# Two chained convolutions with group normalisation: source statistics of three images on ScalarE, group sums on 64x64 parts of TensorE, one bank with its output rows turned

## The chip, the cores and the metric

The kernel runs on one core of a Trainium2 chip. The metric is the device time of one execution. Three timed runs of the kernel before gave 215.18, 215.45 and 215.84 us; the median is 215.45 us. The engines are named as in the profile: PE (TensorE, matmuls; PEld are its weight loads), DVE (VectorE), ACT (ScalarE), POOL (GpSimd) and SP (SyncE, which here issues all transfers).

## The reference

The input x is 8 images of 32 channels, 128 x 128, fp32. Two layers follow each other:

```python
# _gn: 16 groups of two channels, mean and variance over the group, (v - m) / sqrt(s + eps)
x = x + _L0_conv_ref(_gn(x), L0_conv_weight, L0_conv_bias, 1, 1)
x = x + _L1_conv_ref(_gn(x), L1_conv_weight, L1_conv_bias)
```

Layer 1 is an ordinary 3 x 3 convolution with padding 1. Layer 0 is computed in the reference by FFT of the image padded to 256 x 256, and the crop that it takes from the full result,

```python
sh = (fft_H - out_h) // 2
sw = (fft_W - out_w) // 2
out = sp[:, :, sh:sh + out_h, sw:sw + out_w]
```

covers mostly padding: only one corner of the output, some 68 x 68 pixels, gets anything but the bias, and it comes from the opposite corner of the image.

## The kernel before

The host lays an image out in cells of 2 x 2 pixels: the 128 partitions are 2 x 2 pixel positions times 32 channels, and a partition holds 65 x 65 cells (the image with its padding). A 3 x 3 convolution is then a sum over 2 x 2 shifts of the cell grid of 128 x 128 matrices (the weights in Toeplitz form), many of whose blocks are zero. The kernel therefore works TensorE as four tiles of 64 x 64. `product` (L993 to L1021) issues a step as two matmuls on two tiles; the two tiles of a step are a tile set (two of the four, one per row half), and work for different tile sets alternates in the stream so that all four tiles run. A job is one chunk of one convolution of one image; it has two turns, `delta` 0 (four taps) and 1 (two taps), each on one tile set, and accumulates in one of seven PSUM banks. A job's `shift` swaps the tile sets of its turns, and with them the two row halves of its output in the bank; whoever reads the bank has to put that right. For the second convolution the store does (`store`, L531 and L532 write the halves crosswise), for the first convolution all shifts were 0.

The first convolution has three jobs per image (34 x 34 cells: chunks of 12, 11 and 11 rows, `L0_ROWS`), the second eight (8 rows of 64 cells). An operand is either fp32 as it is (`whole`: images 0 to 2 in the first, image 0 in the second convolution, by `WHOLE`), or split in two fp16 halves, high and low, and then each tap takes three products (`PRODUCTS`: high x high, high x low, low x high).

The steps for an image n, with the names that the profile shows:

- `load` on SP, in four pieces of rows (`PIECES`), into one of five buffers `x`.
- `stat` on DVE (L598): eleven `bn_stats` on rectangles of x; `src` (L602): their aggregation into mean and variance of each partition (`mvs`).
- `mom` turns variance into the second moment (L463, L470; L466 to L470 for the second norm). It is on DVE for image 0, on POOL for the others.
- `sums` on PE (`group_sums`, L935 to L943): a 128 x 128 fp32 matmul with `group` adds over the partitions of a group, two columns (mean and second moment). For the second norm of images 1 to 7 a second one with `ones` (L942) adds the second moments over all partitions.
- `copy` (L737 on ACT, L637 on DVE for image 0) takes the group values out of PSUM; `means`, `rstd` on POOL (L480 to L501; DVE for image 0).
- first convolution: `op0` on DVE (L655 to L661) makes the fp32 operand; for split images `d0` (L750) and `hi0` (L758) on ACT, `edges` on POOL and `lo0` on DVE (L689) instead.
- `add` on DVE (L614) adds the bank to the region of x; `rstat` (L630) and `region` (L602) take the statistics again there; then the second `mom`, `sums`, `copy`.
- second convolution: `pad1` (L698, L700), and either `op1` (L668, image 0) or `d1` (L765), `hi1` (L773) on ACT and `lo1` (L706) on DVE.
- `top` on ACT (L743) takes the square root of the sum over all partitions, `power` on DVE (L682) makes a power of two of it, `guard` and `fold` on POOL fit the weights to the image with it, `wscale` (L716) on DVE scales them.
- `evict` on ACT (L784, L787) empties a bank of the second convolution into `stage`, `store` on SP writes it out. The identity of the reference's residual sum is folded into the weights.

`wsum` (L949) is a sum over partitions for the weights' scale. Filler products on zeros (`keep_warm`, L953) stand where PE would wait long.

What sets the order: `work_order` simulates the engines once, at build time, with a cost for every step (`TIME`), due times counted back from the jobs (`FIRST`, `MARGIN`, `STRETCH`, `SOONER`) and rules for which step may go first (`PATIENCE`, `RANK`, `LEAD`). The result is one fixed list per engine; each engine works through its list in order and waits by semaphore.

## Time and profile before

| | before |
|---|---|
| median of three runs | 215.45 us |
| profiled execution, and its span | 215.36 us, 213.6 us |
| PE busy | 206.9 us (97%) |
| DVE busy, instructions | 141.4 us (66%), 300 |
| ACT busy, instructions | 123.8 us (58%), 156 |
| POOL busy | 99.6 us (47%) |
| transfers | 35.18 MB, 320 to 410 GB/s in most of the first 31 us |
| PE clock granted | 0.996 of 2.4 GHz |

The span reaches from the first to the last instruction; the device time has some more around it. A busy PE says little here: matmuls are pipelined, and a matmul's record lasts longer than the array's time for it, so that stalls of a few tenths of a microsecond vanish in the busy time. Where PE loses time is read from the starts of consecutive matmuls. An fp32 matmul has two records (and two in the counts), an fp16 one has one. The chain of waits tells which engine's work the end stands on at each moment.

### The profile page before, as it was taken

The page shows a single profiled execution, that of the slowest core. Times are in us where ns is not written, and L with a number is a line of the kernel's source. Part 1 is how long each engine was busy: PE and PEld are TensorE (multiplying, and loading weights), DVE is VectorE, ACT ScalarE, POOL GpSimd, SP SyncE. Part 2 cuts the span into 40 slices and gives each one's busy share as a digit, 9 for nine tenths or more (in the row PEclk, how much of TensorE's full clock was granted, in tenths as well). Part 3 has the DMA queues.
Part 4 walks back from the last instruction along what each step waited for, and adds up shares of the span by engine and source line. Part 5 has one row for each costly group of instructions (what it writes and reads, how often), then busy time and mean ns, then how long its engine had stood idle before and what let it go on. Part 6 is the DMA issues. An engine that isn't in the chain of part 4 may idle for free.

```text
span 213.6 us, 7498 instructions
## 1 busy us (share of the span) xinstructions
PE 206.9 (97%) x3099; PEld 126.3 (59%) x3099; DVE 141.4 (66%) x300; ACT 123.8 (58%) x156; POOL 99.6 (47%) x332
## 2 busy tenths in 40 slices
PE   7999999999999999999999999999999999999991
PEld 2445447535533776675656787776677785555550
DVE  2887889959997698968888878453774664162000
ACT  2001000033178956968897578878896887797322
POOL 6012401353873474758785775187637634600000
PEclk9999999999999999999999999999999999999998
DMA  6989990004032788860694433721360436436337
GB/s 232 412 302 387 403 392 22 0 2 101 0 103 49 277 277 284 315 211 6 249 311 114 159 75 98 199 61 47 101 201 0 103 101 199 101 98 199 101 98 196
DMA packets 12369, 35.18 MB, mean 165 GB/s; under 512 B 2288, under 2 KB 2544, under 8 KB 12336
## 3 DMA queue, kind: packets, MB, share of 16 engines
q1 hardware_dynamic: 12336, 34.71, 50.3%
q8 instruction: 24, 0.39, 0.7%
q14 instruction: 9, 0.07, 0.1%
HBM read 17.93 MB, written 16.78 MB: 162 GB/s over the span
## 4 chain that ended last, share of the span: by engine, by line
PE 86%; SPq 5%; issue 3%; DMA 3%; ACTq 0%; POOL 0%; ACT 0%
PE acc L1017 81%; DMA x<-x 3%; PE acc L953 2%; SPq L514 2%; PE psg L940 2%; SPq L531 1%; PE psg L942 1%; ACTq L384 0%; SPq L543 0%; PE psg L949 0%; SPq L541 0%; SPq L532 0%; SPq L540 0%; SPq L533 0%; SPq L539 0%
## 5 line engine op out<-in xcount | busy, mean ns | idle before, releaser
L1017 PE MATMUL acc<-lo,w_hi 64*64 64x512 f16 x672 | 79.3, 379 | 0.0
L1017 PE MATMUL acc<-hi,w_hi 64*64 64x512 f16 x672 | 77.6, 379 | 0.0
L1017 PE MATMUL acc<-hi,w_lo 64*64 64x512 f16 x672 | 77.0, 379 | 0.0
L787 ACT ACTIVATE stage<-acc,out_bias,unscale 128x512 f32<-128x512 f32 x56 | 42.1, 772 | 23.5 <-PE acc L1017 23.3
L706 DVE SCALAR_TENSOR_TENSOR lo<-x,rstd,hi 128x1040 f16<-128x1040 f32 (+1 forms) x28 | 36.5, 1307 | 22.2 <-ACT hi L773 22.1
L598 DVE BATCH_NORM_STATS2 bn<-x 128x6 f32<-128x374 f32 (+6 forms) x88 | 43.5, 546 | 5.4 <-DMA x<-x 5.1
L1017 PEld LDWEIGHTS acc<-hi,w_hi 64*64 64x64 f16 x672 | 33.5, 107 | 11.8
L1017 PEld LDWEIGHTS acc<-lo,w_hi 64*64 64x64 f16 x672 | 33.7, 107 | 11.4
L1017 PEld LDWEIGHTS acc<-hi,w_lo 64*64 64x64 f16 x672 | 33.1, 107 | 11.8
L1017 PE MATMUL acc<-hl,w_hi 64*64 64x374 f16 (+1 forms) x360 | 38.1, 328 | 0.0
L765 ACT ACTIVATE x<-x,neg_mean 128x1040 f32<-128x1040 f32 (+1 forms) x28 | 32.5, 1169 | 4.1 <-DVE x L700 4.1
L773 ACT ACTIVATE hi<-x,rstd 128x1040 f16<-128x1040 f32 (+1 forms) x28 | 32.7, 1173 | 0.8 <-POOL rstd L501 0.6
L1017 PE MATMUL acc<-x,w_whole 64*64 64x512 f32 x192 | 26.7, 594 | 0.0
L1017 PE MATMUL acc<-op,w_base 64*64 64x374 f32 (+1 forms) x216 | 24.3, 486 | 0.6 <-issue 0.6
L953 PE MATMUL acc<-zeros 128*128 128x512 bf16 x85 | 21.8, 419 | 1.2 <-DVE zeros L721 1.2
L1017 PEld LDWEIGHTS acc<-hl,w_hi 64*64 64x64 f16 x360 | 19.1, 106 | 5.2 <-issue 0.6
L1017 PE MATMUL acc<-hl,w_lo 64*64 64x374 f16 (+1 forms) x180 | 20.1, 327 | 0.0
L1017 PEld LDWEIGHTS acc<-op,w_base 64*64 64x64 f32 x216 | 13.5, 132 | 8.4 <-issue 4.1
L737 ACT ACTIVATE grouped<-psg 128x2 f32<-128x2 f32 x14 | 2.4, 169 | 27.6 <-PE psg L940 25.5
L953 PEld LDWEIGHTS acc<-zeros 128*128 128x128 bf16 x85 | 8.9, 108 | 12.9 <-issue 4.3
L614 DVE SCALAR_TENSOR_TENSOR x<-acc,unscale,x 128x374 f32<-128x374 f32 (+1 forms) x15 | 9.3, 617 | 9.5 <-PE acc L1017 9.5
L1017 PEld LDWEIGHTS acc<-x,w_whole 64*64 64x64 f32 x192 | 8.7, 132 | 9.5 <-issue 8.3
(119 smaller groups left out, 210.9 us busy)
## 6 DMA issues: line engine op xcount, KB each, us to landing
out<-stage SPq DMA_DIRECT2D x39, 256.0 KB, 3.1
x<-x SPq DMA_DIRECT2D x8, 715.0 KB, 7.2
x<-x SPq DMA_DIRECT2D x8, 552.5 KB, 9.3
x<-x SPq DMA_DIRECT2D x8, 455.0 KB, 8.0
out<-stage SPq DMA_DIRECT2D x7, 512.0 KB, 2.6
x<-x SPq DMA_DIRECT2D x8, 390.0 KB, 5.3
out<-stage SPq DMA_DIRECT2D x22, 128.0 KB, 2.4
w_base<-w SPq DMA_DIRECT2D x1, 256.0 KB, 9.3
```

The lines of the kernel that those rows point to most:

```text
L514: sp.dma_start(xs[n % XB][:, r0:r1, :].rearrange("p y x -> p (y x)"), x[n, :, r0 * SIDE:r1 * SIDE]).then_inc(x_in[n % XB][q], 16)
L531: sp.dma_start(unit[H * a:H * a + H, k, :], ident[H * a:H * a + H, col:col + Q]).then_inc(small_in, 16)
L598: done(nc.vector.bn_stats(bn[n % XB][:, k, :], xs[n % XB][:, r0:r0 + rows, c0:c0 + cols]))
L614: nc.vector.scalar_tensor_tensor(area, psum, FFT_SCALE if whole(0, n) else unscale0[:, 0:1], area, ALU.mult, ALU.add).then_inc(added, 1)
L706: nc.vector.scalar_tensor_tensor(lo1[n % 2][:, r0:r0 + rows, :], xs[n % XB][:, r0:r0 + rows, :], rstd[1][n][:, 0:1], hi1[n % 2][:, r0:r0 + ...
L737: nc.scalar.activation(grouped[kind][n][:], psg[:, 2 * kind:2 * kind + 2], ACT.Identity, scale=PAD_K).then_inc(copied[kind], 1)
L765: nc.scalar.activation(area, area, ACT.Identity, bias=neg_mean[1][n][:, 0:1]).then_inc(d1_ready, 1)
L773: nc.scalar.activation(hi1[n % 2][:, r0:r0 + rows, :], xs[n % XB][:, r0:r0 + rows, :], ACT.Identity, scale=rstd[1][n][:, 0:1]).then_inc(hi ...
L787: nc.scalar.activation(to, acc[:, bank, :], ACT.Identity, bias=out_bias[n][:, 0:1], scale=unscale1[n][:, 0:1]).then_inc(evicted, 1)
L940: ins = nc.tensor.matmul(psg[:, 2 * kind:2 * kind + 2], group[:], mvs[kind][n][:], start=True, stop=True)
L953: nc.tensor.matmul(acc[:, BANKS - 1, :], zeros[:, 0:P], zeros[:], start=True, stop=True)
L1017: mm = nc.tensor.matmul(acc[H * j:H * j + H, turn.bank, 0:rows * cols].rearrange("p (y x) -> p y x", x=cols), w[lanes, col:col + H], rhs[l ...
```

## The change

Named by what it does:

- Images 1 to 3 (`SUMMED`) have no `bn_stats` on the source. ACT reads each of three rectangles (`RECTS`) twice, once with identity and once with square, and hands out the sum along the row (`accum_out`); what it writes besides goes to `hi1` and `lo1` as waste. POOL makes count, mean and rest of it for each rectangle (`triples`), in the form in which the aggregation takes them, and DVE's aggregation waits for that. It also serves the second norm, together with the three `rstat` entries.
- Group sums of images 1 to 7 are two halves of two 64 x 64 matmuls, each half on one tile set. The second half adds to the first and waits for it. The order puts it 400 ns later, with products of the convolution between them where there are any.
- The sum over all partitions (L942), `top` (L743) and the square root are gone. DVE takes the largest group value instead (`transpose`, `tensor_reduce`), and the power of two comes from that; the constants of `guard` follow.
- The second chunk of image 0's first convolution has shift 1 (`SHIFTS_FIRST`), so its rows are turned in its bank, and DVE adds it in two instructions on 64 partitions each, with a wait between them.
- Image 2's first convolution is split in fp16 halves (`WHOLE` is (2, 1)).
- The planner's numbers are others, and a sum now takes time from both tile sets in it (`SUM_TIME`), so the order is new on all engines. Image 2's loads are ahead of the small constants and of the second weights.

```diff
+SUMMED = (1, 2, 3)
+RECTS = [(34, 31, 0, SIDE), (0, 34, REG, SIDE - REG), (0, 34, 0, REG)]
...
-SHIFTS_FIRST = (0, 0, 0)
+SHIFTS_FIRST = (0, 1, 0)
...
-WHOLE = (3, 1)
+WHOLE = (2, 1)
...
-FIRST, MARGIN = 43.35, 653.7
+FIRST, MARGIN = 27.51, 783.4
+SUM_TIME = 200.0
...
-        for k, (r0, rows, c0, cols, q) in enumerate(STATS):
+        if n in SUMMED:
+            for r, (r0, rows, _, cols) in enumerate(RECTS):
+                item(n, ("sum", n, r), "act", 2 * TIME["sum"] + 2 * 0.84 * rows * cols, *[("load", n, q) for q in ((0, 1) if r0 == 0 else (2, 3))])
+            item(n, ("triples", n), "pool", TIME["triples"], *[("sum", n, r) for r in range(len(RECTS))], ("rects",),
+                 *after(("triples",), n, SUMMED[0]))
+        for k, (r0, rows, c0, cols, q) in enumerate(STATS if n not in SUMMED else []):
...
+                what, *args = name
                 rounds.append((start, -1, name, 0))
-                what, *args = name
-                reader = ("scale", *args) if what == "wsum" else ("top" if args[0] and not whole(1, args[1]) else "copy", *args[1 if args[0] and not whole(1, args[1]) else 0:])
+                if by_halves(name):
+                    rounds.append((start + REST, -1, name, 1))
+                for d in range(2):
+                    sets[d] = max(sets[d], start) + SUM_TIME
+                reader = ("scale" if what == "wsum" else "copy", *args)
...
-                nc.vector.bn_aggr(mvs[kind][n][:], bn[n % XB][:].rearrange("p k s -> p (k s)")).then_inc(aggregated[kind], 1)
+                of = bn[n % XB][:].rearrange("p k s -> p (k s)")
+                if n in SUMMED:
+                    dve.wait_ge(tripled, SUMMED.index(n) + 1)
+                    of = of[:, 6 * N0:6 * N0 + 9] if kind == 0 else of[:, 0:6 * N0 + 6]
+                nc.vector.bn_aggr(mvs[kind][n][:], of).then_inc(aggregated[kind], 1)
...
-                nc.vector.scalar_tensor_tensor(area, psum, FFT_SCALE if whole(0, n) else unscale0[:, 0:1], area, ALU.mult,
-                                               ALU.add).then_inc(added, 1)
+                factor = FFT_SCALE if whole(0, n) else unscale0[:, 0:1]
+                if shift_of_first(n, k):
+                    step(nc.vector.scalar_tensor_tensor(area[0:H], psum[H:P], factor, area[0:H], ALU.mult, ALU.add))
+                    nc.vector.scalar_tensor_tensor(area[H:P], psum[0:H], factor, area[H:P], ALU.mult, ALU.add).then_inc(added, 1)
+                else:
+                    nc.vector.scalar_tensor_tensor(area, psum, factor, area, ALU.mult, ALU.add).then_inc(added, 1)
...
+                dve.wait_ge(copied[1], n + 1)
+                step(nc.vector.transpose(spread[:], grouped[1][n][:, 1:2].to_broadcast([P, Q])))
+                step(nc.vector.tensor_reduce(most[:], spread[:], AXIS.X, ALU.max))
+                nc.vector.tensor_scalar(power[n][:].bitcast(I32), most[:].bitcast(I32), 1, EXPONENT, ALU.logical_shift_right,
                                         ALU.bitwise_and).then_inc(power_ready, 1)
+                dve.wait_ge(power_ready, n + 1 - WHOLE[1])
...
-            def top_of(n):
-
-                act.wait_ge(copied[1], n + 1)
-                nc.scalar.activation(top[n][:], psg[:, 4:5], ACT.Sqrt, scale=4.0 * PAD_K).then_inc(topped, 1)
+            def source_sums(n, r):
+
+                r0, rows, c0, cols = RECTS[r]
+                for q in ((0, 1) if r0 == 0 else (2, 3)):
+                    act.wait_ge(x_in[n % XB][q], 16 * (n // XB + 1))
+                if n - 2 in SUMMED:
+                    act.wait_ge(summed, 2 * len(RECTS) * (SUMMED.index(n - 2) + 1))
+                for k, (way, waste) in enumerate(((ACT.Identity, hi1), (ACT.Square, lo1))):
+                    nc.scalar.activation(waste[n % 2][:, r0:r0 + rows, c0:c0 + cols].bitcast(BF16), xs[n % XB][:, r0:r0 + rows, c0:c0 + cols], way,
+                                         accum_out=sums_of[n][:, k, r:r + 1]).then_inc(summed, 1)
...
+                act.wait_ge(summed, 2 * len(RECTS) * len(SUMMED))
...
-            nc.scalar.activation(top[0][:], zeros[:, 0:1], ACT.Sqrt)
+            nc.scalar.activation(table_in[:], zeros[:, 0:1], ACT.Identity)
...
+            def of_rects():
+                for r, (_, rows, _, cols) in enumerate(RECTS):
+                    done(nc.gpsimd.memset(rect_of[:, r:r + 1], 1.0 / (rows * cols)))
+                    for n in SUMMED:
+                        done(nc.gpsimd.memset(triples_of(n)[:, r:r + 1, 0], float(rows * cols)))
...
+            def triples_of(n):
+            def triples(n):
+                k = SUMMED.index(n)
+                pool.wait_ge(summed, 2 * len(RECTS) * (k + 1))
+                total, squares, mean, rest = sums_of[n][:, 0, :], sums_of[n][:, 1, :], triples_of(n)[:, :, 1], triples_of(n)[:, :, 2]
+                done(nc.gpsimd.tensor_tensor(mean, total, rect_of[:], ALU.mult))
+                done(nc.gpsimd.tensor_tensor(rect_part[:], total, mean, ALU.mult))
+                nc.gpsimd.tensor_tensor(rest, squares, rect_part[:], ALU.subtract).then_inc(tripled, 1)
+                pool.wait_ge(tripled, k + 1)
...
-                done(nc.gpsimd.tensor_scalar(limit[:], power[n][:], bound[:, 1:2], None, ALU.max))
+                done(nc.gpsimd.tensor_scalar(limit[:], power[n][:], HALF_BIAS, least[:, 0:1], ALU.mult, ALU.max))
...
-            def group_sums(kind, n):
-                pe.wait_ge(moments[kind], n + 1)
-                pe.wait_ge(group_in, 16)
-                sums_free()
-                sums_written.append(("sums", kind, n))
-                ins = nc.tensor.matmul(psg[:, 2 * kind:2 * kind + 2], group[:], mvs[kind][n][:], start=True, stop=True)
-                if kind and not whole(1, n):
-                    ins = nc.tensor.matmul(psg[:, 4:5], ones[:], mvs[kind][n][:, 1:2], start=True, stop=True)
-                ins.then_inc(sums[kind], 1)
+            def group_sums(kind, n, half):
+
+                to, moving = psg[:, 2 * kind:2 * kind + 2], mvs[kind][n]
+                if half == 0:
+                    pe.wait_ge(moments[kind], n + 1)
+                    pe.wait_ge(group_in, 16)
+                    sums_free()
+                    sums_written.append(("sums", kind, n))
+                if not by_halves(("sums", kind, n)):
+                    nc.tensor.matmul(to, group[:], moving[:], start=True, stop=True).then_inc(sums[kind], 2)
+                    return
+                if half == 1:
+                    pe.wait_ge(halves_summed[kind], 2 * (n + 1 - EARLY))
+                for j in range(2):
+                    lanes, outs = slice(H * (j ^ half), H * (j ^ half) + H), slice(H * j, H * j + H)
+                    nc.tensor.matmul(to[outs, :], group[lanes, outs], moving[lanes, :], start=half == 0,
+                                     stop=half == 1).then_inc(sums[kind] if half else halves_summed[kind], 1)
```

The order, at three places. DVE, from the end of image 0's first operand (`op_0`) on, before (`mvs_1` is image 1's aggregate, the additions are image 0's):

```order
L661 MEMSET op_0 32x9
L598 BN_STATS bn<-x 128x6 x4
L602 BN_AGGR mvs_1<-bn 128x2
L598 BN_STATS bn<-x 128x6 x2
L614 SCALAR_TENSOR_TENSOR x<-acc,x 128x12x34
L614 SCALAR_TENSOR_TENSOR x<-acc,x 128x11x34
L624 MEMSET x 64x34
L625 MEMSET x 32x11
L626 MEMSET x 32x12
L630 BN_STATS bn<-x 128x6
```

and now:

```order
L705 MEMSET op_0 32x9
L604 TENSOR_REDUCE w_max<-w_base 128x1
L611 TENSOR_SCALAR bound<-psg 128x1
L613 TENSOR_SCALAR bound<-bound 128x1
L615 RECIPROCAL part<-bound 128x1
L617 TENSOR_SCALAR part<-part 128x1
L619 TENSOR_SCALAR scale<-part 128x1
L621 TENSOR_SCALAR unscale<-bound 128x1
L642 BN_AGGR mvs_1<-bn 128x2
L659 SCALAR_TENSOR_TENSOR x<-acc,x 128x12x34
L656 SCALAR_TENSOR_TENSOR x<-acc,x 64x11x34
L657 SCALAR_TENSOR_TENSOR x<-acc,x 64x11x34
L659 SCALAR_TENSOR_TENSOR x<-acc,x 128x11x34
```

The statistics of images 1 and 2 are gone from there, the first weight scale has come in, and the aggregation of image 1 stands directly ahead of image 0's additions.

ACT, from its start, before (`grouped_1` is the copy of image 1's group values, `stage` an eviction):

```order
L800 ACT_TABLE_LOAD
L800 ACTIVATE top<-zeros 128x1
L797 ACTIVATE w_whole<-w_base 128x512
L737 ACTIVATE grouped_1<-psg 128x2
L737 ACTIVATE grouped_2<-psg 128x2
L784 ACTIVATE stage<-acc,out_bias 128x512
L792 ACTIVATE w_hi<-w_base,scale 128x512
```

and now (`sums_of` are the handed-out sums, of image 1, then image 2):

```order
L855 ACT_TABLE_LOAD
L855 ACTIVATE root_table<-zeros 128x1
L796 ACTIVATE hi_1,sums_of<-x 128x34x34
L796 ACTIVATE lo_1,sums_of<-x 128x34x34
L796 ACTIVATE hi_1,sums_of<-x 128x2015
L796 ACTIVATE lo_1,sums_of<-x 128x2015
L796 ACTIVATE hi_1,sums_of<-x 128x34x31
L796 ACTIVATE lo_1,sums_of<-x 128x34x31
L796 ACTIVATE hi_0,sums_of<-x 128x2015
L796 ACTIVATE lo_0,sums_of<-x 128x2015
L785 ACTIVATE grouped_1<-psg 128x2
L796 ACTIVATE hi_0,sums_of<-x 128x34x34
```

The copy of image 1's group values stands behind the first rectangle of image 2. Ten more such rows follow before the first eviction.

PE, around the second norm's sum of image 2 in the middle of image 1's second convolution, before:

```order
L1017 MATMUL acc<-lo_1,w_hi 64x512 x2
L940 MATMUL psg<-mvs_2,group 128x2
L942 MATMUL psg<-mvs_2,ones 128x1
L1017 MATMUL acc<-hi_1,w_hi 64x512 x4
L1017 MATMUL acc<-hi_1,w_lo 64x512 x2
```

and now:

```order
L1098 MATMUL acc<-hi_1,w_lo 64x512 x4
L1023 MATMUL psg<-mvs_2,group 64x2 x2
L1098 MATMUL acc<-lo_1,w_hi 64x512 x2
L1098 MATMUL acc<-hi_1,w_lo 64x512 x2
L1098 MATMUL acc<-lo_1,w_hi 64x512 x2
L1023 MATMUL psg<-mvs_2,group 64x2 x2
L1098 MATMUL acc<-lo_1,w_hi 64x512 x8
```

Six products (three steps) stand between the two halves of the sum.

## Rows read from the trace of the kernel before

**Rows 1.** Chain that ended last: start us, us, what

```profile
26.62 4.42 PE acc L953 x20
...
32.20 8.85 PE acc L1017 x84
...
177.91 30.42 PE acc L1017 x552
```

**Rows 2.** Two stretches: PE, PEld, DVE, ACT, POOL busy us (instructions); clock, DMA share, GB/s

```profile
10.00:30.00 20.00, 19.73 (x128) 9.67 (x127) 17.17 (x58) 0.80 (x2) 4.20 (x16) 1.00 0.98 373
...
45.00:67.00 22.00, 22.00 (x215) 10.17 (x208) 17.71 (x43) 11.03 (x17) 13.80 (x43) 1.00 0.19 50
```

**Rows 3.** VectorE in order of time: start us, us, instruction, idle before

```profile
11.49 0.55 DVE L598 BATCH_NORM_STATS2 bn<-x 128x6 f32<-128x374 f32 x1 [0.35 <-DMA x<-x]
...
19.31 1.33 DVE L598 BATCH_NORM_STATS2 bn<-x 128x6 f32<-128x341 f32 x3
...
29.36 0.49 DVE L598 BATCH_NORM_STATS2 bn<-x 128x6 f32<-128x374 f32 x1
...
30.72 0.88 DVE L655 TENSOR_SCALAR op<-x,neg_mean,rstd 128x1156 f32<-128x1156 f32 x1
...
32.02 0.09 DVE L661 MEMSET op<- 32x33 f32 x1
```

**Rows 4.** ScalarE in order of time

```profile
0.72 1.28 ACT L800 ACT_TABLE_LOAD   x1 [0.72 <-PEq L1081]
...
60.72 0.17 ACT L737 ACTIVATE grouped<-psg 128x2 f32<-128x2 f32 x1 [0.89 <-PE psg L940]
...
61.89 1.26 ACT L750 ACTIVATE d<-x,neg_mean 128x1156 f32<-128x1156 f32 x1
...
63.06 1.21 ACT L773 ACTIVATE hi<-x,rstd 128x1105 f16<-128x1105 f32 x1
```

**Rows 5.** VectorE groups by form: busy us, mean ns, idle before

```profile
L614 DVE SCALAR_TENSOR_TENSOR x<-acc,x 128x374 f32<-128x374 f32 x6 | 3.2, 529 | 0.3 <-PE acc L1017 0.3
...
L630 DVE BATCH_NORM_STATS2 bn<-x 128x6 f32<-128x374 f32 x16 | 8.0, 536 | 0.1
```

**Rows 6.** Page, costliest groups: products of the first convolution

```profile
L1017 PE MATMUL acc<-op,w_base 64*64 64x374 f32 (+1 forms) x216 | 24.3, 486 | 0.6 <-issue 0.6
...
L1017 PE MATMUL acc<-hl,w_hi 64*64 64x374 f16 (+1 forms) x360 | 38.1, 328 | 0.0
...
L1017 PE MATMUL acc<-hl,w_lo 64*64 64x374 f16 (+1 forms) x180 | 20.1, 327 | 0.0
```

**Rows 7.** TensorE in order of time around two group sums

```profile
81.02 0.38 PE L1017 MATMUL acc<-lo,w_hi 64*64 64x512 f16 x2
...
81.87 0.41 PE L1017 MATMUL acc<-hi,w_hi 64*64 64x512 f16 x4
...
97.15 0.38 PE L1017 MATMUL acc<-hi,w_hi 64*64 64x512 f16 x2
...
97.78 0.41 PE L1017 MATMUL acc<-hi,w_lo 64*64 64x512 f16 x4
```

**Rows 8.** TensorE groups by form: weight loads, group sums

```profile
L1017 PEld LDWEIGHTS acc<-op,w_base 64*64 64x64 f32 x216 | 13.5, 132 | 8.4 <-issue 4.1 <-DVE op L661 0.8 <-PE acc L1017 0.2
...
L1017 PEld LDWEIGHTS acc<-hi,w_hi 64*64 64x64 f16 x672 | 33.5, 107 | 11.8
...
L940 PE MATMUL psg<-mvs,group 128*128 128x2 f32 x32 | 5.9, 255 | 0.3 <-POOL mvs L470 0.3
...
L942 PE MATMUL psg<-mvs,ones 128*128 128x1 f32 x14 | 2.5, 250 | 0.0
```

**Rows 9.** GpSimd in order of time

```profile
17.25 0.24 POOL L844 TENSOR_SCALAR shift<-b 128x1 f32<-128x1 f32 x1 [2.00 <-DMA b<-bias]
...
24.31 0.19 POOL L490 TENSOR_TENSOR gain<-grouped 128x1 f32<-128x1 f32 x1 [0.79 <-ACT grouped L737]
...
26.92 0.19 POOL L480 TENSOR_TENSOR neg_mean<-zero_pool,grouped 128x1 f32<-128x1 f32 x1
```

More of the change, by code:

```diff
@@ L99, in whole, with by_halves @@
     return n < WHOLE[conv]
+def by_halves(name):
+    return name[0] == "sums" and name[2] >= EARLY
 def steps_of(job, delta):
@@ L241, in work_order @@
                 item(n, ("rstd", kind, n), "pool", TIME["chain"], ("copy", kind, n), *after(("rstd", kind), n))
-    pending = [Job(n, 0, k, 0) for n in range(LAG) for k in range(N0)]
+    pending = [Job(n, 0, k, shift_of_first(n, k)) for n in range(LAG) for k in range(N0)]
     for n in range(images):
@@ L443, in conv_blocks @@
             for name in ("aggregated", "moments", "sums", "copied", "centred", "var_ready", "root_ready", "rstd_ready")]
-        topped, power_ready = sem("topped"), sem("power_ready")
+        halves_summed = [sem(f"halves_summed_{kind}") for kind in range(2)]
+        power_ready, summed, tripled = sem("power_ready"), sem("summed"), sem("tripled")
         w_sum_read, biases_ready = sem("w_sum_read"), sem("biases_ready")
@@ L635, in copy @@
             def copy(kind, n):
-                dve.wait_ge(sums[kind], n + 1)
+                dve.wait_ge(sums[kind], 2 * n + 2)
                 nc.vector.tensor_scalar(grouped[kind][n][:], psg[:, 2 * kind:2 * kind + 2], PAD_K, None,
@@ L799, in _ @@
             act.wait_ge(zeros_ready, 1)
[L800 to L801 removed]
+            nc.scalar.activation(table_in[:], zeros[:, 0:1], ACT.Identity)
+            does = dict(whi=weight_high, copy=copy, sum=source_sums, d0=centre0, hi0=high0, d1=centre1, hi1=high1, evict=evict, base=weight_copy)
             for what, *args in order["act"]:
@@ L910, in _ @@
             small = dict(mom=moments_of, means=means_of)
-            does = dict(wlo=weight_rest, constants=of_biases, clear=clear, pow=power_of, rstd=deviations, edges=clear_edges, guard=guard,
+            does = dict(wlo=weight_rest, constants=of_biases, rects=of_rects, triples=triples, clear=clear, pow=power_of, rstd=deviations, edges=clear_edges, guard=guard,
                         fold=fold)
```

55 lines of the change are left out of this document (32 added, 23 removed).

## The prediction, made before the changed kernel was run

> **What bounds the kernel now.** I read the chain of waits first. From 32.20 us on it is TensorE almost alone, and its last stretch of products starts at 177.91 and lasts 30.42 us [rows 1]; what follows (last eviction, last store) takes the 5.2 us up to the span's 213.6. So a microsecond saved on TensorE after 32.20 comes off the end, and so does an earlier start of that stretch. Before it, at 26.62, stand 4.42 us of filler products on zeros: image 0's first convolution is through and image 1's operand isn't there. The table by stretches says who is late: from 10 to 30 us VectorE is busy 17.17 of 20 us and ScalarE 0.80 [rows 2]. VectorE's own order shows what it does meanwhile: statistics of images 1 and 2, from 19.31 to 29.36, squeezed between image 0's steps; image 1's operand is begun at 30.72 and ends with the memset at 32.02, and TensorE goes on at 32.20 [rows 3]. After 45 us ScalarE is half busy too (11.03 of 22). TensorE itself loses time only at the group sums, as below. The granted clock in rows 2 is 1.00, which is the 2.4 GHz level, in both stretches; filler products stand before and between, so I put nothing on the clock.
>
> **Part 1: an earlier start of the long stretch.** Image 1's statistics go to ScalarE: three rectangles, each read twice (sum, sum of squares), 1156 + 2015 + 1054 = 4225 elements per reading. The nearest row is a centring pass over 1156 elements; consecutive ones start 1.17 us apart (61.89, 63.06) [rows 4]. 4225 elements are then 4.28 us, twice 8.55. What handing out a sum adds isn't in the trace; bounds are nothing and one small activation, 0.17 [rows 4], per pass. I take the upper one: 8.55 + 6 x 0.17 = 9.6. The first can start at 11.49, when the second piece of image 1 is in [rows 3]. So they end at 21.1; three small GpSimd steps make triples of them (such steps start 0.27 apart [rows 9]: 0.9 with the hand-over), and VectorE's aggregation, for which everything behind it in its queue waits, image 0's additions first, starts at 22.0. From there VectorE has: aggregation 0.45; the additions, 0.57, twice 0.53 for the chunk whose two lane halves are now added apart plus 0.1 for the wait between them, and 0.53; three statistics with memsets 2.3; aggregation 0.45; five moment steps 0.95; image 1's operand with its memsets 1.4 (30.72 to 32.1). The single durations are those of VectorE's rows [rows 3, 5]; the 0.57 is the form of 408 columns at the 374 form's rate. Sum 7.8, so the operand is ready at 29.8 and not at 32.1. The second input of that step, image 1's deviation, comes over ScalarE's copy, which now stands behind a 2015-element double pass: 21.1 + 4.5 = 25.6, then the GpSimd chain of 2.8 (24.31 to 27.11) [rows 9]; that gives 28.4, in time for the step's start at 28.4 with nothing to spare. I take 2.0 us off. Bounds: 3.0 if the hand-out is free, nothing if ScalarE needs 0.35 us more per pass of image 1. The turned chunk evens out the two tile sets in image 0's first convolution, which ends earlier for it; that is inside this term, as the additions no longer wait for it. The same goes for the first weight sum, now put between products of image 0.
>
> **Part 2: image 2's first convolution in three fp16 products instead of fp32.** The page has 216 fp32 products for three images, 72 each, and 360 + 180 in fp16 for five images, 108 each [rows 6]; they have 374 or 408 columns, 385 on average (408 + 374 + 374 over three). One fp16 product of 512 columns costs the array 30.42/552 = 0.055 us [rows 1], so one of 385 columns 0.0415, and an fp32 one twice that. 72 x 0.083 = 6.0; 108 x 0.0415 = 4.5. It saves 1.5 us. In exchange ScalarE has two passes (2.3) and VectorE one of 1.4 where it had a like one; they are in part 5.
>
> **Part 3: group sums on 64x64 parts.** A sum on the full array stops both tile sets. Where it stands alone the products around it start at 97.15 and 97.78, 0.63 apart, and where the extra product on ones stands behind it 81.02 and 81.87, 0.85 apart; in undisturbed work four of them, two on each tile set, take 4 x 0.055 = 0.22, so one set starts a step every 0.22 [rows 1, 7]. So a lone sum costs 0.41 and a pair 0.63. By count (32 and 14 instructions, two each) there are 16 sums, 7 of them pairs [rows 8]; 13 sums, 6 lone and 7 pairs, fall after 32.20: 6 x 0.41 + 7 x 0.63 = 6.9 us. After the change the product on ones is gone (its maximum is taken by VectorE from the group values, some 0.6 us for each image there, under TensorE's work), and each sum is two halves of two 64x64 products, some products of the convolution between them. No row shows one. From below: one fp32 weight load, 0.13 [rows 8], laid bare; from above: the pair's 0.63. I take one bare load for each half, 0.13 x 2, and some issue time: 0.3. 13 x 0.3 = 3.9, so 3.0 us are saved; with the bounds between 5.2 saved and 1.3 lost. The second half waits for the first by semaphore, and everything on TensorE queues behind it; the order leaves six products between them here, 6 x 0.055 = 0.33 us, which should about cover the way through the array and back.
>
> A rule speaks against this part. The Trainium skill (TensorE: Matmul & The Clock Gate, Part 3, on what overlaps and what doesn't) says that a weight load overlaps running matmuls only where its row group differs; here both row groups always run. By it each load of a sum would also wait for the products in flight, and the parts would cost as much as the full array or more. The rows speak against the rule for ordinary products: they start every 0.22 us although each needs a load of 0.11 [rows 1, 8]. I keep 0.3, and the dear case is a rival.
>
> **Part 4: the weight sums.** Two of them stood after 32.20 on the full array; one moves ahead. By a lone sum's price that is 0.4.
>
> **Part 5: ScalarE's start-up load.** Eighteen passes are new: 3 x 9.6 = 28.8. From 11.5, with two copies (0.3), two weight passes (1.3) and image 2's centring and scaling (2.3), its queue reaches the end of image 2's high half at 44.3 to 44.8. TensorE's order asks for that half after image 1's first convolution (6.0), 40 fp32 products of 512 columns (each two instructions: 80 x 0.11 = 8.8) and two or three sums (1.0): 29.9 + 15.8 = 45.7. So there is 1 us of cover. Behind it, the first evictions and image 1's passes queue up on ScalarE, which had idled half the time there [rows 2] and now hardly does. I charge 0.5 us for hold-ups. VectorE loses 33 statistics of about 0.5 each [rows 3] and has cover everywhere after that. DMA: image 2 is loaded ahead of the small constants and the second weights; GpSimd's bias step waits for the constants, some 5 us later than its 17.25 [rows 9] (image 2 is 2.1 MB, and the transfers move about 400 GB/s), so about 22.3, and stands ahead of image 1's moments on its queue. By the 25.6 above that is covered.
>
> **Sum:** 2.0 + 1.5 + 3.0 + 0.4 - 0.5 = 6.4. The profiled execution took 215.36 (span 213.6), the median is 215.45, no difference that matters. 215.36 - 6.4 = 209.0.
>
> **Rivals.** (a) The sums on parts are no cheaper: 0.53 to 0.63 each. For it: every fp32 sum needs two loads in a row on the same tile, and a two-column product hides none; against it: no drain of both sets. 13 x (0.58 - 0.3) = 3.6 more: 212.6. (b) ScalarE is the bound of the start-up, and the kernel gets slower. All of its queue up to image 2's high half is serial, with 1 us of cover; once a pass costs 0.1 more than my 1.17-per-1156 plus 0.17, the eighteen are 1.8 later. The gain of 6.4 is gone from about 0.45 us per pass on, (6.4 + 1)/18 = 0.41 plus my bound; at 0.5 per pass it is 9 - 1 = 8.0 later, 217. For it: a price with no row. Against it: plain passes are regular to a few hundredths. A switch of function tables at each change from identity to square would do it at once (one load takes 1.28 us [rows 4]), but the new order has a single table load, at its head. (c) The stretch after 60 us gives the start back: the whole order is planned anew, and where TensorE waits for high or low halves it runs dry. For it: VectorE waits for ScalarE's high halves already, and ScalarE gets 29 us more; against it: that load lies before 45 us and TensorE has no idle time of that kind now. It would take parts 1 and 2 away and part of 3: 213.5 to 215.5. (d) The gain is larger: sums at 0.15 and a free hand-out, 209.0 - 2.0 - 1.0 = 206.0.
>
> **Chances.** My forecast with its own range of 206.8 to 211: 0.60. (d) 0.14, (a) 0.13, (c) 0.07, (b) 0.06. No change is within 0.3% (0.65 us), what a measurement can tell here. Faster 0.90: my case, (d), (a) and half of (c). Same 0.04. Slower 0.06, (b). The range for 8 in 10 is 205.6 to 212.6: it takes in (d) and ends at (a).
>
> **What would show it.** Part 1: the first product of image 1's first convolution at 30.0 to 30.5 instead of 32.2, ScalarE's last reading of image 1 at about 21. Part 2: 4.5 us of products. Part 3: products around a half sum start no more than 0.15 further apart than elsewhere; a gap of 0.3 at each half means (a). Part 5: no gap where image 2's fp16 products begin, near 45 us; if ScalarE's readings of 2015 elements take over 2.4 us each, (b) is on. If TensorE's last stretch still ends after 206 although it started at 30, (c) or (a) took it.

## The result

The changed kernel took 213.25 us (median of 4 runs, 212.34 to 213.62), the kernel before 215.5 beside it. The ratio is 0.9895, with a 95% interval from 0.9868 to 0.9922: faster by about 1%, 2.2 us, where 6.4 had been forecast. The profiled execution took 212.34 us. TensorE's granted clock was 0.992 over the span (0.996 before) and 1.00 from 10 to 205 us in both, the 2.4 GHz level, so the clock plays no part. The profiled execution is the fastest of the four, 0.9 us below their median; what is read from it is a little too good for the kernel after.

The page of the kernel after, busy time of each engine (us, share of the span, instructions). ScalarE has the sums of images 1 to 3 and went up; GpSimd, of which the prediction hardly spoke, is busy 108.7 us:

```profile
span 210.5 us, 7766 instructions
PE 198.7 (94%) x3195; PEld 129.0 (61%) x3197; DVE 130.1 (62%) x280; ACT 151.4 (72%) x187; POOL 108.7 (52%) x354
```

**The start went as forecast.** ScalarE of the kernel after, in order of time (start us, us, instruction), the first two of image 1's six passes and the last:

```profile
11.35 1.20 ACT L796 ACTIVATE hi<-x 128x1156 bf16<-128x1156 f32 x1 [9.14 <-DMA x<-x]
12.45 0.18 ACT L796 ACTIVATION_READ_ACCUMULATOR hi<-x 128x1 f32 x1
12.53 1.18 ACT L796 ACTIVATE lo<-x 128x1156 bf16<-128x1156 f32 x1
...
18.65 1.09 ACT L796 ACTIVATE lo<-x 128x1054 bf16<-128x1054 f32 x1
19.64 0.18 ACT L796 ACTIVATION_READ_ACCUMULATOR lo<-x 128x1 f32 x1
```

The hand-out of a sum is an instruction of its own, 0.18 us, which overlaps the pass before it by 0.1: passes of 1156 elements start 1.18 apart, no more than plain ones [rows 4]. Image 1 is summed by 19.8 us. On VectorE and TensorE of the kernel after, the last step of image 1's operand and the first products that read it:

```profile
30.01 0.09 DVE L705 MEMSET op<- 32x33 f32 x1
```

```profile
30.19 1.24 PE L1098 MATMUL acc<-op,w_base 64*64 64x408 f32 x10 [0.62 <-issue]
```

30.19 against 32.20 [rows 1], the 2.0 us of part 1. This start moves from one execution to the next: in the profiles of the experiments that leave the start's order alone it stands at 30.00, 30.23, 30.63, 30.77 and 31.00 (`after` with an edit) and at 32.14 and 33.00 (`before` with an edit). The means with the two profiles above, 30.47 and 32.45, are 2.0 apart as well; a difference of some tenths between two single profiles says nothing.

**Behind it TensorE waits where it did not wait before.** What TensorE waited for in the whole span (engine, line, releaser: us in total, times, longest), before and after:

```profile
PE acc L1017 <- issue: 0.6, 1, 0.6
PE psg L940 <- POOL mvs L470: 0.3, 1, 0.3
```

```profile
PE psg L1023 <- POOL mvs L504: 3.3, 4, 1.2
PE acc L1098 <- issue: 0.6, 1, 0.6
```

A group sum (L1023) now waits for the last of GpSimd's moment steps (L504). TensorE works its queue in order, so all products stand behind the waiting sum. One such place, TensorE of the kernel after:

```profile
150.28 0.38 PE L1098 MATMUL acc<-lo,w_hi 64*64 64x512 f16 x2
150.29 0.38 PE L1098 MATMUL acc<-hi,w_hi 64*64 64x512 f16 x2
151.56 0.22 PE L1023 MATMUL psg<-mvs,group 64*64 64x2 f32 x2 [0.89 <-POOL mvs L504]
151.58 0.41 PE L1098 MATMUL acc<-lo,w_hi 64*64 64x512 f16 x2
```

No product starts between 150.29 and 151.58; elsewhere each of the two tile sets starts one every 0.22 us. Such gaps end at 89.96 (0.5), 126.77 (1.2), 131.56 (1.6) and 151.56 (1.3). Now GpSimd and VectorE in the same stretch:

```profile
148.43 1.06 POOL L500 TENSOR_TENSOR square<-mvs,shift 128x1 f32<-128x1 f32 x1 [2.14 <-issue]
149.57 1.14 POOL L501 TENSOR_TENSOR square<-square,mvs 128x1 f32<-128x1 f32 x1
150.78 0.19 POOL L502 TENSOR_TENSOR mvs<-mvs,shift_sq 128x1 f32<-128x1 f32 x1
151.05 0.19 POOL L503 TENSOR_TENSOR mvs<-mvs,shift 128x1 f32<-128x1 f32 x1
151.32 0.19 POOL L504 TENSOR_TENSOR mvs<-mvs,square 128x1 f32<-128x1 f32 x1
```

```profile
147.84 0.45 DVE L642 BATCH_NORM_AGGREGATE mvs<-bn 128x2 f32<-128x66 f32 x1
148.21 2.45 DVE L754 SCALAR_TENSOR_TENSOR lo<-x,rstd,hi 128x1040 f16<-128x1040 f32 x2
```

Five steps over one column, all of one form. Three take 0.19 us; the two that start while VectorE is in a low-half step (two inputs, image and high half) take 1.06 and 1.14, each until 0.04 us after the end of that step (the row shows two such steps merged, 148.21 to 149.45 and 149.36 to 150.66). The moments take 3.1 us (148.43 to 151.51) where the planner's table has 1.6 for them. It need not be the moment steps themselves: at 126.77 they take 0.19, but the two rounding steps of the weights ahead of them in GpSimd's queue took 1.32 and 1.27. In the kernel before the sums behind 32 us started 0.40 to 3.53 us after their moments were ready, and the smallest distances were 0.40, 0.41 and 0.51; after, five sums behind 80 us start 0.06 us behind them and a sixth 0.12.

What does the holding up can be read from one place of the kernel before, GpSimd and VectorE in order of time:

```profile
116.38 0.19 POOL L468 TENSOR_TENSOR mvs<-mvs,shift_sq 128x1 f32<-128x1 f32 x1
116.65 0.19 POOL L469 TENSOR_TENSOR mvs<-mvs,shift 128x1 f32<-128x1 f32 x1
116.92 1.20 POOL L470 TENSOR_TENSOR mvs<-mvs,square 128x1 f32<-128x1 f32 x1
```

```profile
116.21 0.64 DVE L614 SCALAR_TENSOR_TENSOR x<-acc,unscale,x 128x408 f32<-128x408 f32 x1 [0.49 <-PE acc L1017]
116.77 1.30 DVE L706 SCALAR_TENSOR_TENSOR lo<-x,rstd,hi 128x1040 f16<-128x1040 f32 x1
```

Both VectorE steps are the same instruction. The addition (L614) has one input from PSUM and one from SBUF, and beside it GpSimd's steps take 0.19; the low half (L706) has both inputs from SBUF, and the next step is held. So it is not the kind of the instruction.

**The tail is longer by 1.1 us.** From TensorE's last product to the span's end it was 4.65 us before (208.93 to 213.58) and is 5.8 after (204.68 to 210.47). In after three evictions stand back to back at 203.42 (2.11 us) and SyncE issues its last store at 207.00.

So of the span's 3.1 us, 2.0 come from the start and 2.2 from the long stretch (176.7 us to 174.5, where 4.4 had been expected), less the 1.1 of the tail.

### The profile page after: what moved, and what is told of

It reads as the page before. It is cut to its first block and busy times, and to the rows that moved or that the text cites. A ratio compares the mean times of both kernels' runs of the same rounds, so it can differ in the third digit from the quotient of the medians.

```text
span 210.5 us, 7766 instructions
## 1 busy us (share of the span) xinstructions
PE 198.7 (94%) x3195; PEld 129.0 (61%) x3197; DVE 130.1 (62%) x280; ACT 151.4 (72%) x187; POOL 108.7 (52%) x354
## 5 line engine op out<-in xcount | busy, mean ns | idle before, releaser
L1098 PE MATMUL acc<-hi,w_lo 64*64 64x512 f16 x672 | 79.8, 379 | 0.0
L1098 PE MATMUL acc<-hl,w_hi 64*64 64x374 f16 (+1 forms) x432 | 44.9, 328 | 0.0
L754 DVE SCALAR_TENSOR_TENSOR lo<-x,rstd,hi 128x1040 f16<-128x1040 f32 (+1 forms) x28 | 37.6, 1350 | 7.4 <-ACT hi L828 7.4
L1098 PEld LDWEIGHTS acc<-hi,w_lo 64*64 64x64 f16 x672 | 35.0, 107 | 10.8
L634 DVE BATCH_NORM_STATS2 bn<-x 128x6 f32<-128x374 f32 (+6 forms) x55 | 27.2, 546 | 4.6 <-DMA x<-x 4.5
L1098 PEld LDWEIGHTS acc<-hl,w_hi 64*64 64x64 f16 x432 | 23.3, 106 | 4.2
L1098 PE MATMUL acc<-hl,w_lo 64*64 64x374 f16 (+1 forms) x216 | 23.3, 327 | 0.0
L1034 PE MATMUL acc<-zeros 128*128 128x512 bf16 x75 | 19.3, 413 | 1.4 <-DVE zeros L769 1.2
L796 ACT ACTIVATE hi<-x 128x1156 bf16<-128x1156 f32 (+2 forms) x9 | 12.5, 1391 | 9.4 <-DMA x<-x 9.4
L1098 PE MATMUL acc<-op,w_base 64*64 64x374 f32 (+1 forms) x144 | 15.5, 490 | 0.8 <-issue 0.6
L674 DVE BATCH_NORM_STATS2 bn<-x 128x6 f32<-128x374 f32 (+1 forms) x24 | 12.1, 551 | 2.7 <-POOL x L931 2.6
```

Source lines behind the costliest of these rows:

```text
L634: done(nc.vector.bn_stats(bn[n % XB][:, k, :], xs[n % XB][:, r0:r0 + rows, c0:c0 + cols]))
L674: done(nc.vector.bn_stats(bn[n % XB][:, k, :], X[:, r0:r0 + rows, 0:REG]))
L754: nc.vector.scalar_tensor_tensor(lo1[n % 2][:, r0:r0 + rows, :], xs[n % XB][:, r0:r0 + rows, :], rstd[1][n][:, 0:1], hi1[n % 2][:, r0:r0 + ...
L796: nc.scalar.activation(waste[n % 2][:, r0:r0 + rows, c0:c0 + cols].bitcast(BF16), xs[n % XB][:, r0:r0 + rows, c0:c0 + cols], way, accum_ou ...
L1034: nc.tensor.matmul(acc[:, BANKS - 1, :], zeros[:, 0:P], zeros[:], start=True, stop=True)
L1098: mm = nc.tensor.matmul(acc[H * j:H * j + H, turn.bank, 0:rows * cols].rearrange("p (y x) -> p y x", x=cols), w[lanes, col:col + H], rhs[l ...
```

## The experiments

### The sums, moved without anything else

In after, sums later, and in before, sums sooner:

```diff
+    rounds = [(r[0] + (1500), *r[1:]) if r[2][0] == "sums" and r[0] > 80000 else r for r in rounds]
```

> The kernel after, with every group sum that its order puts later than 80 us into the kernel standing 1.5 us (some 27 products) later in TensorE's stream; the lists of all other engines are the same. Theory A (the missing gain is TensorE waiting at group sums for GpSimd's moments, with all products queued behind): the gaps of 0.5 to 1.7 us at 89.96, 106.04, 126.77, 131.56, 151.56 and 172.65 shrink to about 0.3 each, the time falls by about 3 us to 210.3 (209.3 to 211.3). Rival 1 (the sums' consumers are late too, so that the time only moves to another wait, of the fp16 operands on the chain behind the sum): 212.5 to 214.5, with new gaps before products of the next convolution. Rival 2 (the gaps are the price of the 64x64 parts themselves): gaps stay as they are wherever the sums stand, 213.3.

212.81 us, ratio 0.9887 (0.9868 to 0.9905): some 0.2 to 0.4 us better than after, which the intervals don't tell from nothing. The gaps at the sums went, as theory A said, but the time did not: rival 1. What TensorE waited for in this run:

```profile
PE acc L1099 <- DVE x L660: 1.4, 3, 0.8
...
PE acc L1099 <- ACT stage L843: 1.1, 2, 0.7
...
PE psg L1024 <- POOL mvs L505: 0.6, 1, 0.6
```

Instead of 3.3 us for moments it waits 2.5 us for banks that VectorE's additions and ScalarE's evictions give back. Those queues hold the readers of the group values; my reading is that delayed sums delay these, and what stands behind them. The place of the sums is not the cause by itself: the moments are late for everybody.

```diff
+    rounds = [(r[0] + (-1500), *r[1:]) if r[2][0] == "sums" and r[0] > 40000 else r for r in rounds]
```

> The kernel before, with every group sum that its order puts later than 40 us standing 1.5 us earlier in TensorE's stream. There the sums start 0.40 to 3.53 us after their moments are ready; with 1.5 us taken away six of them would start before that, short by 0.05, 0.26, 0.22, 0.99, 1.10 and 1.09. Theory A: those shortfalls come back as waits of TensorE, 3.7 us in all, less what an earlier hand-over gives: 218 to 219.3. Rival (waits at sums are made good elsewhere): 215 to 216.

218.28 us, ratio 1.0148 (1.0118 to 1.0178): 3.1 us slower than the 215.13 beside it, near the low end of theory A. Its profile has 2.5 us of waits for moments (0.3 in before). Waits at the sums are not made good elsewhere. Before had been living on the distance between moments and sums.

### The low half with one input

The low halves of both convolutions (L737, L754), VectorE's longest steps, get one SBUF input less; same size, 1.28 us for 1040 elements where it was 1.33, and behind each a read of the accumulator of 0.08. The kernel leaves the high half out of the difference, so TensorE multiplies other numbers, in the same count and size, and the output is not the convolution. The edit of L754 (that of L737 is alike):

```diff
-                nc.vector.scalar_tensor_tensor(lo1[n % 2][:, r0:r0 + rows, :], xs[n % XB][:, r0:r0 + rows, :],
-                                               rstd[1][n][:, 0:1], hi1[n % 2][:, r0:r0 + rows, :], ALU.mult,
-                                               ALU.subtract).then_inc(lo1_ready, 1)
+                nc.vector.tensor_scalar(lo1[n % 2][:, r0:r0 + rows, :], xs[n % XB][:, r0:r0 + rows, :], rstd[1][n][:, 0:1], 0.0,
+                                        ALU.mult, ALU.add, accum_out=spill[:, (at := next(spills)):at + 1]).then_inc(lo1_ready, 1)
```

> The kernel after, with VectorE's two-input steps for the low halves replaced by one-input steps of the same size (the image times its factor, with the high half not taken off, so the low products are computed on other numbers; the work of TensorE is the same in count and size). Theory B (GpSimd's small steps stretch to 1.1 to 1.3 us because a two-input step of VectorE holds them up, and the moments come late for it): GpSimd's steps beside the low-half steps go back to about 0.19 us, the moments come 1 to 2 us sooner, the gaps at 126.77, 131.56 and 151.56 shrink, time 210.5 to 212. Rival (GpSimd is slow there for another reason, such as its own waits on semaphores): steps of 1.1 to 1.3 us stay, 213.3.

207.95 us, ratio 0.9657 (0.9639 to 0.9675): 5.3 us faster than after (5.1 by the ratios to the kernel before), more than theory B had given. Its long stretch took 169.3 us, where after took 174.5. GpSimd's busy time fell from 108.7 to 81.5 us with the same 354 instructions. GpSimd and VectorE at the same place of this run:

```profile
144.72 0.19 POOL L502 TENSOR_TENSOR square<-mvs,shift 128x1 f32<-128x1 f32 x1 [2.14 <-issue]
144.99 0.19 POOL L503 TENSOR_TENSOR square<-square,mvs 128x1 f32<-128x1 f32 x1
...
145.80 0.19 POOL L506 TENSOR_TENSOR mvs<-mvs,square 128x1 f32<-128x1 f32 x1
```

```profile
144.51 1.23 DVE L755 TENSOR_SCALAR_CACHE_REDUCE lo<-x,rstd 128x1040 f16<-128x1040 f32 x1
```

VectorE is in a step as long as before, and GpSimd's steps take 0.19 beside it. The moments are through in 1.3 us. What holds GpSimd up here is the second SBUF input. The Trainium skill (SBUF — State Buffer, section "Who interferes with whom") has this as a rule: a VectorE instruction with two SBUF inputs contends with a GpSimd instruction that reads SBUF, and one with at most one SBUF input doesn't, outside the 2-port perf modes, which a tensor_scalar can enter only if it doesn't write out its accumulator; these runs agree. So one input alone is not enough. Two of VectorE's steps with one input and no accumulator do hold GpSimd up: beside L712, which normalises image 0 in place, and L764, which scales the weights, its 0.19 us steps take 0.31 to 0.44 in the kernel after, until 0.05 us after VectorE's step. GpSimd and VectorE of the kernel after:

```profile
42.80 0.38 POOL L501 TENSOR_TENSOR square<-square,mvs 128x1 f32<-128x1 f32 x1
```

```profile
42.19 0.94 DVE L712 TENSOR_SCALAR x<-x,neg_mean,rstd 128x520 f32<-128x520 f32 x2
```

The same edit on the kernel before:

> The kernel before with the same one-input low-half steps of VectorE as in the run on after (low products on other numbers, the same work in count and size). Both kernels have stretched GpSimd steps; the question is whether they cost time in before. Theory B (before had 0.4 to 3.5 us of slack between moments and sums, so that stretching cost it little, and the change exposed it): 213.5 to 215, at most 1.5 us faster than before, so that the change is worth 6 to 7 us without the stretching, as forecast. Rival (the stretching costs both kernels alike, and the missing gain has another cause): 209.5 to 211.5.

215.33 us, ratio 1.0002 (0.9990 to 1.0013). In before GpSimd got the same relief (busy 95.6 to 76.6 us between 10 and 205 us), and the time did not move by a tenth. The group of last moment steps shows the relief too, 490 ns each in before and 205 in this run. This is the run that settles it: the stretching was there before and cost nothing, and after the change it costs 5.3 us. Without it the change is worth 215.33 - 207.95 = 7.4 us.

To price the halves where nothing waits for moments, the one-input kernel got its sums on the full array again:

> The after kernel with one-input low-half steps (207.95 measured) and, in addition, each halved group sum as one full-array product at the first half's place. Where sums wait for nothing, the price of the form shows bare: by the losses around single sums (0.21 to 0.44 us as halves, 0.46 to 0.69 full) 13 sums x 0.3 = 3.9 more, 211.3 to 212.3. Rival (the halves are worth as little here as in the kernel with waits, where the difference was 0.5): 208 to 209.

On top of the edit above:

```diff
-                if not by_halves(("sums", kind, n)):
+                if by_halves(("sums", kind, n)) and half == 1:
+                    return
+                if half == 0:
```

211.2 us, ratio 0.9804 (0.9783 to 0.9825): 3.25 us more than with halves, for 14 sums 0.23 each. Halves are the cheaper form where no sum waits for moments.

> The kernel after, each of its halved group sums as one full-array fp32 product of 2 columns at the place of the first half; the second half is dropped, all other engines' lists are the same. If the parts are cheaper, as the forecast has it (0.3 against 0.41 to 0.5 for a sum, and a drain of both sets), the time rises by 14 sums x 0.1 to 0.2 = 1.4 to 2.8 us, to 215 to 216. Rival (the parts are no cheaper, or dearer, the second half having its own price): 211.5 to 213.3, that is no slower than after.

The same edit on after: 213.76 us, ratio 0.9924 (0.9900 to 0.9947), 0.5 us slower than after (the intervals overlap), less than expected. The same saving of some 3 us is worth 0.5 while TensorE, once through its products, has to wait for moments anyway.

### Two parts undone, with the order planned anew

```diff
-SHIFTS_FIRST = (0, 1, 0)
+SHIFTS_FIRST = (0, 0, 0)
```

> The after kernel, planned anew, with no chunk of image 0's first convolution turned. Theory (the turn evens out the two tile sets in the start, where TensorE waits for operands anyway): image 0's first convolution ends some 0.5 to 1 us later, the one addition is whole again (0.57 less on VectorE), the long stretch starts within 0.5 us of 30.2 and the time is 213 to 214. Rival (the start of image 1 hangs on image 0's last product): 1 to 2 us later, 214.3 to 215.3.

215.19 us, ratio 0.9994 (0.9971 to 1.0016). That is 1.9 us slower than after, a time inside the rival's range, but not for the rival's reason: the long stretch starts at 30.62, within 0.5 us of after as the first theory had it and within the scatter of starts above. The stretch itself is longer, 178.2 us against 174.5; this belongs to the new order as a whole, in which TensorE waited 4.2 us for moments:

```profile
PE psg L1023 <- POOL mvs L504: 4.2, 3, 2.4
```

```diff
-SUMMED = (1, 2, 3)
+SUMMED = (1,)
```

> The after kernel, planned anew, with ScalarE summing image 1 alone; images 2 and 3 have their statistics by VectorE again. Theory (the start comes from image 1's sums alone): the long stretch still starts by 30.2; ScalarE has 12 passes less; time 212.5 to 214. Rival (ScalarE's sums of images 2 and 3 also carry the gain, VectorE being loaded to 60 us): 215 to 217.

220.77 us, ratio 1.0266 (1.0226 to 1.0305), slower than any theory. VectorE of this run, behind image 0's statistics:

```profile
27.26 2.69 DVE L634 BATCH_NORM_STATS2 bn<-x 128x6 f32<-128x390 f32 x6
29.98 0.76 DVE L642 BATCH_NORM_AGGREGATE mvs<-bn 128x2 f32<-128x66 f32 x2
```

Statistics of the next image stand ahead of image 1's operand again, and the long stretch starts at 33.08. In this order the early start needs image 2 on ScalarE too: my reading that image 1's sums alone carry it was wrong. Both runs change the whole order with the part, and both again wait at the sums (4.8 us in the second), so they do not price a part by themselves.

### The moments moved to VectorE, and the tail

```diff
+    for name in [name for name in order["pool"] if name[0] == "mom" and name[2] >= EARLY]:
+        order["pool"].remove(name)
+        order["dve"].insert(order["dve"].index((("src", "region")[name[1]], name[2])) + 1, name)
```

> The kernel after with the moment steps of images 1 to 7 (two or five one-column steps each) taken from GpSimd's list and put into VectorE's right behind the aggregation that they read; nothing else moves. VectorE's own steps aren't held up by its two-input steps, and GpSimd keeps 49 steps less. Theory B (the missing gain is GpSimd's steps held up behind VectorE's two-input steps, the moments among them): the moments are ready 0.5 to 2 us sooner, the waits at 126.77, 131.56 and 151.56 go, the time falls by 2 to 3 us to 210.5 to 211.5; not by the whole 5.3, since GpSimd's later chain (deviation, weights) stays held up. Rival (49 small steps in VectorE's queue, 7 us in all, delay its additions and low halves as much): 212.5 to 214.5.

208.4 us, ratio 0.9673 (0.9651 to 0.9695): 4.8 us faster than after, better than theory B had given, and here the output is the convolution. VectorE of this run, at the place shown above:

```profile
144.51 0.45 DVE L645 BATCH_NORM_AGGREGATE mvs<-bn 128x2 f32<-128x66 f32 x1
145.00 0.16 DVE L503 TENSOR_TENSOR square<-mvs,shift 128x1 f32<-128x1 f32 x1
...
145.77 0.16 DVE L507 TENSOR_TENSOR mvs<-mvs,square 128x1 f32<-128x1 f32 x1
145.97 2.52 DVE L757 SCALAR_TENSOR_TENSOR lo<-x,rstd,hi 128x1040 f16<-128x1040 f32 x2
```

The moments are ready 0.97 us after the aggregation (144.96 to 145.93), where it was 3.2. TensorE's list of waits has no moments in it any more; the only one for a bank is small:

```profile
PE acc L1101 <- ACT stage L845: 0.2, 1, 0.2
```

GpSimd's other steps are still held up (its group of rounding steps for the high weights takes 701 ns each, 237 in the one-input run), and it hardly matters: 208.4 against 207.95. The moments were the place where it hurt.

> The kernel before with the same edit as in the 208.4 us run: the moment steps of images 1 to 7 moved from GpSimd into VectorE's list right behind the aggregation. Theory B (in before the sums stand 0.4 to 3.5 us behind their moments, so earlier moments are worth nothing there, and the edit's 4.8 us on after are the change's own new wait): 215 to 216, no difference, or up to 1 us slower, since VectorE is the busier engine in the start of before. Rival (the edit is a plain improvement that would have helped before too): 211 to 213.5.

215.96 us, ratio 1.0026 (1.0014 to 1.0039): the same edit makes before slower by 0.6 us. It is no general improvement; it pays where the moments have become the last to arrive.

```diff
...
+            act.wait_ge(evicted, evicted_all[n])
+            nc.scalar.dma_start(out[n, 0:H, to], stage[H:P, k, cols]).then_inc(stored[k], 16)
+            nc.scalar.dma_start(out[n, H:P, to], stage[0:H, k, cols]).then_inc(stored[k], 16)
```

> The kernel after with the last chunk's two store halves issued by ScalarE behind its last eviction, not by SyncE behind the four others. In after the last store is issued at 207.00, 1.47 us after the last eviction ends (205.53), SyncE having five issues of about 0.55 us each in a row before it. Theory (the issue chain sets the tail): the last issue is 0.8 to 1.0 us earlier, 212.2 to 212.6. Rival (the transfers' own time and queue set the end): within 0.3 of after.

212.48 us, ratio 0.9868 (0.9836 to 0.9900), against 0.9895 of after; the intervals overlap. The last issues do come sooner behind the last eviction (the last ends 1.25 us after it, 2.07 in after), but in the profile the span ends 5.6 us after TensorE's last product, against 5.8.

> Both edits together: moments of images 1 to 7 on VectorE, and the last chunk's stores issued by ScalarE. The two gains lie at different places, so they should add: 209.6 to 210.6 if theory B and the tail theory hold; 0.8 to 1.0 below the run with the moments alone.

208.21 us, ratio 0.9672 (0.9648 to 0.9696), against 0.9673 without the tail edit: nothing. SyncE's and ScalarE's last issues:

```profile
201.48 0.55 ACTq L867 DMA_DIRECT2D out<-stage  x1
202.07 0.61 ACTq L868 DMA_DIRECT2D out<-stage  x1
```

The last issue ends at 202.68, the span at 206.2; without the edit 203.36 and 206.3. So 0.7 us less of issuing end in 0.1 us less of span. The transfers themselves set the end there: once the last issue is out, the DMA engines are full until 205 us. Time, clock, busy share of the DMA engines and GB/s of this run:

```profile
202.00:203.00 1.00, 1.00 0.91 260
203.00:204.00 1.00, 1.00 0.99 252
204.00:205.00 1.00, 1.00 0.96 336
```

The last transfer lands 3.5 us behind the last issue's end in this run, 2.9 in after, 2.3 in before. In before the last six store issues took 4.2 us and the DMA engines had room left between them (0.67 busy from 210 to 211); in after the last six took 3.4 us. That fits the longer landing; no run tests it.

## Why the prediction was wrong

The time, 213.25, fell outside the range (205.6 to 212.6) by 0.65 us, and next to a case to which I had given 0.07.

- **Part 1, the start: right.** 2.0 us forecast and measured. The upper bound for the hand-out of a sum was too dear (image 1 was summed at 19.8, not 21.1); VectorE then waited 1.20 us for TensorE ahead of the turned chunk's addition, so the 1.3 us were not all used. The term came out right by two misses that cancel.
- **Part 2, fp16 for image 2: not priced.** 144 fp32 products are left of 216. In the profile of after they start 0.085 us apart and the fp16 ones of 408 columns 0.044, where I had put 0.083 and 0.0415 for 385 columns. No run shows what this is worth in time.
- **Part 3, the sums: undersized.** Halves against full sums are 3.25 us in the clean pair of runs; the product on ones, gone in both, comes on top, up to 7 x 0.22 = 1.5 by the prediction's own prices. I had 3.0 for the two together, 1.4 of it for the form: 13 times 0.41 less 0.3. Rival (a), dear parts, falls. By the rule of the Trainium skill that stood for it (TensorE: Matmul & The Clock Gate, Part 3) the parts would have cost as much as the full array or more; they cost 0.23 us less each.
- **The sum of the parts: right in size, in part by luck.** Parts 1 to 4 were 6.9 us in the forecast. Bare of the hold-ups the change gave 7.4 us, and with the moments on VectorE 6.9 (215.29 to 208.4). But part 3 was up to 1.7 us larger than forecast, and the tail, 1.1 us longer in these runs too, took most of that.
- **Part 5, the hold-ups: the step that failed.** I charged 0.5 us, all on ScalarE's start-up, and gave VectorE "cover everywhere after that". GpSimd came into that sum with one bias step. I took each sum at its own price, as if its moments would stand ready as in rows 8, where the sums waited 0.3 us in all, and never asked by how much they had been ready there. The distance was 0.40 us at the least. The new order took it away at six sums, and the stretched moments became the last to arrive: 3.8 us of the long stretch by the profiles (174.5 us against 170.7 with the moments on VectorE; 5.2 against the 169.3 of the one-input run), 4.8 and 5.3 us in the runs. Why the order left so little distance no run shows; its table had 1.6 us for moments that took 3.1.
- **Rival (c) came nearest in time and place, not in mechanism.** It said 213.5 to 215.5, the stretch after 60 us giving the start back, but put that on ScalarE's high halves. TensorE's list of waits in after has none for ScalarE. Nor did the sign show that I had given for (c) and (a), a last stretch of products that ends after 206: it ended at 204.68.
- **Rival (b): a slip in its sum.** The gain would be gone at 0.41 us per pass above my 0.17, that is 0.58 and not 0.45. It doesn't matter: passes that hand out a sum start 1.18 us apart, plain ones 1.17.
- **The tail: not foreseen.** I kept the 5.2 us behind the last stretch; 1.1 us more went there.

The sign stood in the profile of before. GpSimd's groups by form, the same kind of step on one column at two places:

```profile
L470 POOL TENSOR_TENSOR mvs<-mvs,square 128x1 f32<-128x1 f32 x14 | 6.9, 490 | 1.1
...
L501 POOL TENSOR_TENSOR rstd<-gain,root 128x1 f32<-128x1 f32 x14 | 2.7, 190 | 1.2
```

490 ns and 190 ns for one column each: the first group is held up by something in some of its executions (its median is 190, its longest 1251), and it is the step that the sums wait for.

## What to carry to other kernels

When a change makes the bounding engine faster, list every wait of it with the time by which the awaited result was early; the smallest of these distances is what the gain can eat before it turns into stalls. A group whose mean is well above that of the same form elsewhere is held up, and a hold-up that costs nothing in one order can cost the whole gain in the next: test it by taking it away in both kernels. Tiny steps on the way to TensorE that have become the last to arrive are better on the engine that computed their input than on GpSimd beside VectorE's two-input steps; where they aren't the last, the move can cost a little, 0.6 us in the kernel before.

## What the runs showed of the hardware

- A one-column GpSimd moment step of 0.19 us that starts inside a low-half step of VectorE (two SBUF inputs) ends 0.04 to 0.05 us after that step does: 19 such steps in the profiles of the two kernels took 0.61 to 1.26 us. One more, which started 0.02 us behind VectorE's step (156.86 in before), took 0.19. Beside a one-input step of the same size with an accumulator they take 0.19, beside additions with one input from PSUM and one from SBUF 0.19 to 0.20. VectorE's step is no longer for it in before (1.29 us in both forms) and hardly in after (1.33 against 1.28).
- VectorE's one-input TENSOR_SCALAR steps without an accumulator hold GpSimd up as well, for their own shorter time (0.35 to 0.59 us each in after).
- GpSimd's memsets, which only write, aren't held up beside the low-half steps. GpSimd and VectorE of the kernel after:

```profile
167.29 0.12 POOL L929 MEMSET x<- 64x34 f32 x1 [6.40 <-DVE x L659]
167.47 0.15 POOL L930 MEMSET x<- 32x33 f32 x1
```

```profile
167.08 1.30 DVE L754 SCALAR_TENSOR_TENSOR lo<-x,rstd,hi 128x1040 f16<-128x1040 f32 x1
```

- The hand-out of a ScalarE sum is a 0.18 us instruction that overlaps its pass; consecutive 1156-element passes with a sum start 1.18 us apart.
- A group sum on 64x64 parts costs TensorE 0.23 us less than one on the full array (207.95 against 211.2 us for 14 sums), although it is four two-column products instead of one.
